# A two-layer graph network: results one VectorE step later, a reordered way to the edge places, and two MLP steps in opposite row halves

## The diff under test

Five things are edited. (1) The MLP's weight rows for the edge features are loaded twice, to partitions 0 to 63 and 64 to 127; step q's means are written to row half q, and both steps' first matmuls are issued one after the other with 64 rows each, into different banks. The pieces are ordered by quarter of the hidden layer and then by step. The zero filling of the padding goes. (2) VectorE's normalization of pair 6 moves from ahead of the counts to behind the start places. (3) The hidden products of pair 7 move to between the steps that make the start places; its means are made before. (4) In the dense stage a near tile's result moves from step 7 to step 0 of the next tile, and a dense tile's from step 6 to 7. (5) The sums of the next near tile begin two steps later, and no two fall in one step.

```diff
-        free = (finish[-1] + 1) * ST + 1 if finish else 0
+        free = (finish[-1] + 1) * ST + 3 if finish else 0
         for c in range(GC):
-            quad_step.append(max(fetch_step[(g * GC + c + 1) * WS - 1] + LANDED, free))
+            quad_step.append(max([fetch_step[(g * GC + c + 1) * WS - 1] + LANDED, free] + [n + 1 for n in quad_step[-1:]]))
...
+        def hidden_bank(q, k, own):
+            return bank[(4 + q, 4 + q - 2 * k, 4 + k)[own]]
...
-                sp.dma_start(w1a[0:FE, :], w1[0:FE, :]).then_inc(s_w, 16)
+                for q in range(2):
+                    sp.dma_start(w1a[q * FE:(q + 1) * FE, :], w1[0:FE, :]).then_inc(s_w, 16)
...
             # scalar engine, after the edge stage
-                h1(BODIES - 1, 0)
-                sd_of(BODIES - 1, 1)
-                h1(BODIES - 1, 1)
...
-            layer0(BESIDE)
+            hidden(BESIDE, 0)
+            hidden(BESIDE, 1)
+            h1(BESIDE - 1, 0)
+            sd_of(BESIDE - 1, 1)
+            h1(BESIDE - 1, 1)
+            for q in range(2):
+                sd_of(BESIDE, q)
+            for q in range(2):
+                h1(BESIDE, q)
...
             # tensor engine
-            def hidden(i, q, k, b, own=0):
+            def hidden(i, k, b, q, own=0):
+                cols = slice((2 * k + b) * P, (2 * k + b + 1) * P)
+                if q == 0:
+                    qs = range(1 if own == 2 else 2)
...
+                    for e in qs:
+                        pe.matmul(hidden_bank(e, k, own)[:, b * NM:(b + 1) * NM], w1a[e * FE:(e + 1) * FE, cols],
+                                  aggn[e * FE:(e + 1) * FE, e, :], start=True, stop=False)
...
                 u = 2 * i + q
-                pe.matmul(o, w1a[:, cols], aggn[:, q, :], start=True, stop=False)
                 for h in range(DH):
-                    ins = pe.matmul(o, w1b[:, h, cols], h0T[:, bass.ds(2 * u, 2), h, :], start=False, stop=(h == DH - 1))
+                    ins = pe.matmul(hidden_bank(q, k, own)[:, b * NM:(b + 1) * NM], w1b[:, h, cols],
+                                    h0T[:, bass.ds(2 * u, 2), h, :], start=False, stop=(h == DH - 1))
...
-            pieces = [(hidden, q, k, b) for q in range(2) for k in range(2) for b in range(2)]
+            pieces = [(hidden, k, b, q) for k in range(2) for b in range(2) for q in range(2)]
...
+            part_hidden(0, 0)
+            part_hidden(0, 1)
             pe.wait_ge(s_acc, 1)
             counts_by_node(4 * (BESIDE + 1), T).then_inc(s_cntp, 1)
+            part_hidden(1, 0)
             pe.wait_ge(s_cnt, 1)
...
+            part_hidden(1, 1)
             pe.wait_ge(s_totb, 1)
...
-            layer0(BESIDE)
+            inverses(BESIDE + 1)
+            for q in range(2):
+                all_outer(BESIDE, q)
...
             # vector engine
-                ln1(BODIES - 1, 0)
-                low_part(BODIES - 1, 0)
-                x1_stats(BODIES - 1, 1)
-                ln1(BODIES - 1, 1)
-                low_part(BODIES - 1, 1)
...
             dve.tensor_scalar(startu[:, :], bank[0][:, 0:DB], float(E - SL), None, ALU.min).then_inc(s_start, 1)
+            ln1(BESIDE - 1, 0)
+            x1_stats(BESIDE - 1, 1)
+            low_part(BESIDE - 1, 0)
+            ln1(BESIDE - 1, 1)
+            low_part(BESIDE - 1, 1)
...
-                        if t > 0 and s == 6:
+                        for g in ended:
+                            if s == 0:
+                                result(DT + g, place[DT + g], 2, g or None, bank[7])
+                        if t > 0 and s == 7:
                             result(t - 1, place[t - 1], 1 - par, (t - 1) // 2 or None, bank[5 - par])
-                        for g in ends:
-                            if s == 7:
-                                result(DT + g, place[DT + g], 2, g or None, bank[7])
```

More of the change, by code:

```diff
@@ L125, in gnn_kernel @@
     assert TF % XL == 0 and XPARTS * SPAN == U - 1 and XL == 2 * SPAN and XPARTS == BODIES - 1 and FE == 64 and NP >= N + WIN
-    assert finish[-1] < DT and len(order) == TN and max(fetch_step) < STEPS - ST and T == TN + 1 and DB % KB == 0 and CB == U and BC * KEYS <= 512
+    assert finish[-1] < DT - 1 and len(order) == TN and max(fetch_step) < STEPS - ST and T == TN + 1 and DB % KB == 0 and CB == U and BC * KEYS <= 512
     assert KEY0 == BESIDE + 1 and PAUSES[-1] == KB - 1 and E < 2 ** 24 and GR <= P and GB * GR <= 512
@@ L462, in load_weights @@
                     sp.dma_start(b1T[:, :], b1.rearrange("(h p) -> p h", p=P)).then_inc(s_w, 16)
-            sp.wait_ge(s_zero, 2)
+            sp.wait_ge(s_zero, 1)
             load_x(0)
@@ L535, in _ @@
             pool.memset(xr[:, TF:T, :], 0.0).then_inc(s_zero, 1)
-            pool.memset(w1a[:, :], 0.0).then_inc(s_zero, 1)
             pool.memset(viol[:, :], 0.0)
@@ L569, in _ @@
             pool.memset(acc[:, :], 0.0).then_inc(s_const, 1)
-            pool.memset(aggn[:, :, :], 0.0)
             pool.wait_ge(s_idx_act, CH)
@@ L581, in _ @@
             with pool.If(in_windows(pool)):
-                pool.wait_ge(s_w, 8 * 16)
+                pool.wait_ge(s_w, 9 * 16)
                 loop(pool, add_b2, 0, U)
@@ L665, in _, with hidden @@
                 roots(part)
[L668 to L672, removed]
+            def hidden(i, k, own=0):
+                for q in range(1 if own == 2 else 2):
+                    if k == 0 and later(i):
+                        act.wait_ge(s_outp[q], i)
                     act.wait_ge(s_hidp[q], 2 * i + k + 1)
                     for b in range(2):
-                        ins = act.activation(hids[:, q, 2 * k + b, :], bank[4 + k - 2 * q * own][:, b * NM:(b + 1) * NM],
+                        ins = act.activation(hids[:, q, 2 * k + b, :], hidden_bank(q, k, own)[:, b * NM:(b + 1) * NM],
                                              ACT.Relu, bias=b1T[:, 2 * k + b:2 * k + b + 1])
@@ L778, in _ @@
                 any_layer0(0)
-                loop(act, any_layer0, 1, BESIDE)
+                loop(act, any_layer0, 1, BESIDE - 1)
+                hidden(BESIDE - 1, 0)
+                hidden(BESIDE - 1, 1)
+                sd_of(BESIDE - 1, 0)
             def copy_keys(n):
@@ L792, in layer0 @@
             def layer0(i, n=None):
-                hidden(i, 0)
+                hidden(i, 0, own=1)
                 hidden(i, 1, own=1)
@@ L802, in layer0 @@
                     copy_places(n)
-            layer0(BESIDE)
+            hidden(BESIDE, 0)
[7 more added lines that the diff above has]
+                h1(BESIDE, q)
             for n in range(NK - 1):
                 layer0(KEY0 + n, n)
-            hidden(U // 2 - 1, 0)
+            hidden(U // 2 - 1, 0, own=1)
             hidden(U // 2 - 1, 1, own=1)
@@ L812, in _ @@
             copy_places(NK - 1)
-            hidden(U // 2, 0)
+            hidden(U // 2, 0, own=2)
+            hidden(U // 2, 1, own=2)
             def copy_counts(t, par, s):
@@ L933, in edge_sums @@
                 return ins
-            def hidden(i, q, k, b, own=0):
-                u = 2 * i + q
[L939 to L952, removed]
-                pe.matmul(o, w1a[:, cols], aggn[:, q, :], start=True, stop=False)
+            def hidden(i, k, b, q, own=0):
[3 more added lines that the diff above has]
+                    for e in qs:
+                        if b == 0:
+                            if k == 0:
+                                if not later(i):
+                                    pe.wait_ge(s_const, 2)
+                                pe.wait_ge(s_agg[e], i + 1)
+                            if own or k == 1 or later(i):
+                                pe.wait_ge(s_hids[e], 2 * i + (k - (own > 0)))
+                    for e in qs:
+                        pe.matmul(hidden_bank(e, k, own)[:, b * NM:(b + 1) * NM], w1a[e * FE:(e + 1) * FE, cols],
+                                  aggn[e * FE:(e + 1) * FE, e, :], start=True, stop=False)
+                    if k == 0 and b == 0:
+                        pe.wait_ge(s_h0T, 2 * i + len(qs))
+                u = 2 * i + q
                 for h in range(DH):
-                    ins = pe.matmul(o, w1b[:, h, cols], h0T[:, bass.ds(2 * u, 2), h, :], start=False, stop=(h == DH - 1))
+                    ins = pe.matmul(hidden_bank(q, k, own)[:, b * NM:(b + 1) * NM], w1b[:, h, cols],
+                                    h0T[:, bass.ds(2 * u, 2), h, :], start=False, stop=(h == DH - 1))
                 if b == 1:
@@ L959, in outer @@
             def outer(i, q, t, half):
-                if t == 0 and half == 0:
-                    if later(i):
+                if t == 0:
+                    if half == 0 and later(i):
                         pe.wait_ge(s_x1[q], i)
-                    pe.wait_ge(s_hids[q], 2 * i + 2)
+                    pe.wait_ge(s_hids[q], 2 * i + 1 + half)
                 for b in range(half * HB // 2, (half + 1) * HB // 2):
@@ L969, in outer, with all_hidden @@
                     ins.then_inc(s_outp[q], 1)
```

(36 more changed lines are left out.)

## What the kernel has to compute

```python
def reference(x, src, dst, edge_attr_64, W1, b1, W2, b2, w_neigh, w_self, b_self):
    h = jnp.maximum(_layernorm(x), 0.0)
    agg = segment_sum(edge_attr_64, dst) / jnp.maximum(counts(dst), 1.0)[:, None]
    x = x + (jax.nn.relu(jnp.concatenate([agg, h], axis=1) @ W1 + b1) @ W2 + b2)
    h = jnp.maximum(_layernorm(x), 0.0)
    neigh = segment_sum(h[src], dst) / jnp.maximum(counts(dst), 1.0)[:, None]
    return x + h @ w_self.T + b_self + neigh @ w_neigh.T
```

## The kernel as it stood

| | before |
|---|---|
| time, median of 3 | 1185.54 us (1184.25 to 1187.23) |
| profiled execution, time / span | 1184.26 / 1182.5 us |
| TensorE matmul (PE) busy | 1111.2 us (94%) |
| VectorE (DVE) busy | 804.9 us (68%) |
| ScalarE (ACT) busy | 506.7 us (43%) |
| GpSimd (POOL) busy | 458.0 us (39%) |
| PE busy, 310 to 347.6 us | 37.35 of 37.60 us |
| PE busy, 347.6 to 362.2 us | 8.84 of 14.60 us, granted clock 0.66 |
| PE busy, 362.2 to 455 us | 92.80 of 92.80 us |
| PE busy, 479 to 1182 us | 684.07 of 703 us |

### Profiler output for the unedited kernel

One profiled execution on the slowest core, in us unless ns is written; L12 is line 12 of the kernel. 1 busy time (PEld: TensorE's weight loads), 2 busy tenths in 40 slices (PEclk: granted clock), 3 DMA queues, 4 the chain that ended last, 5 costly groups with the idle time before them and its releaser, 6 DMA issues.

```text
span 1182.5 us, 29871 instructions
## 1 busy us (share of the span) xinstructions
PE 1111.2 (94%) x11532; PEld 833.8 (71%) x11532; DVE 804.9 (68%) x1858; ACT 506.7 (43%) x973; POOL 458.0 (39%) x428
## 2 busy tenths in 40 slices
PE   3689999999998997899999999999999999999998
PEld 2677787778777886567667666766666666666665
DVE  6877878877872658766665666666666676666662
ACT  4445545333111555444444443444444444444451
POOL 3111111110004550556555554646555555565600
PEclk9899999999998999899999999999999999999999
DMA  7766655545561210222222222222222222222200
GB/s 247 233 198 198 192 157 161 162 149 158 172 211 46 75 53 33 65 79 77 75 77 74 80 78 72 77 74 75 77 75 79 76 77 73 77 77 72 82 10 18
DMA packets 69018, 122.29 MB, mean 103 GB/s; under 512 B 11206, under 2 KB 31386, under 8 KB 68892
## 3 DMA queue, kind: packets, MB, share of 16 engines
q1 hardware_dynamic: 51740, 75.12, 20.5%
q0 software_dynamic: 17152, 45.48, 13.4%
HBM read 107.61 MB, written 12.95 MB: 102 GB/s over the span
## 4 chain that ended last, share of the span: by engine, by line
PE 86%; DVE 6%; DMA 2%; DVEq 2%; issue 2%; ACT 2%; SPq 0%; ACTq 0%
PE bank L1175 34%; PE couples L1168 10%; PE couples L1008 9%; PE bank L1194 7%; PE bank L966 7%; PE bank L955 6%; PE bank L953 4%; PE bank L1206 2%; DMA kreg<-in_edge_attr_dram 2%; PE bank L1186 2%; PE couples L1013 2%; DVE oreg L1602 2%; PE couples L955 1%; PE couples L922 1%; PE couples L953 1%
## 5 line engine op out<-in xcount | busy, mean ns | idle before, releaser
L611 POOL DMA_INDIRECT wide<-h_table,aggn x324 | 364.4, 1125 | 318.3 <-PE couples L1168 281.1
L1175 PE MATMUL bank<-hreg,areg 128*128 128x512 f16 x1960 | 480.4, 382 | 0.0
L820 ACT ACTIVATE areg<-couples 128x784 bf16<-128x784 f32 x320 | 263.5, 824 | 376.1 <-PE couples L1168 376.1
L1175 PEld LDWEIGHTS bank<-hreg,areg 128*128 128x128 bf16 x1960 | 252.7, 144 | 99.7 <-issue 1.1
L1602 DVE TENSOR_TENSOR hids<-iota,kreg 128x1024 bf16<-128x1024 f16 x320 | 186.8, 625 | 51.9 <-PE couples L1168 50.5
L1602 DVE TENSOR_TENSOR oreg<-iota,kreg 128x1024 bf16<-128x1024 f16 x320 | 187.5, 627 | 39.6 <-PE couples L1168 39.3
L1008 PEld LDWEIGHTS couples<-oreg,kreg 128*64 128x64 f32 x3232 | 116.7, 141 | 64.7 <-issue 63.3
L1008 PE MATMUL couples<-oreg,kreg 128*64 128x48 f32 x3232 | 138.0, 230 | 21.1 <-DVE oreg L1355 14.5
L1355 DVE TENSOR_TENSOR oreg<-iota,wide 128x384 f32<-128x384 f32 x202 | 123.3, 611 | 4.4 <-issue 1.3
L579 POOL TENSOR_TENSOR xr<-xr,b2bc 128x512 f32 x25 | 33.2, 1329 | 225.7 <-ACT h0buf L701 225.7
L1168 PEld LDWEIGHTS couples<-oreg 128*128 128x128 bf16 x1280 | 70.6, 98 | 54.7 <-issue 22.1
(11 more groups left out here) (169 smaller groups left out, 1091.1 us busy)
## 6 DMA issues: line engine op xcount, KB each, us to landing
kreg<-in_edge_attr_dram SPq DMA_DIRECT2D x202, 256.0 KB, 2.8
h_table<-hreg SPq DMA_DIRECT2D x25, 256.0 KB, 2.4
xr<-in_x_dram SPq DMA_DIRECT2D x6, 1024.0 KB, 7.7
wide<-h_table,aggn POOLq DMA_INDIRECT x324, 3.0
out_dram<-hbuf SPq DMA_DIRECT2D x40, 128.0 KB, 1.7
wide<-in_L_gnn_W_dram SPq DMA_DIRECT2D x2, 512.0 KB, 8.9
out_dram<-h0buf SPq DMA_DIRECT2D x8, 128.0 KB
hreg<-in_dst_dram SPq DMA_DIRECT2D x1, 512.0 KB
```

Source lines behind the costliest of these rows:

```text
L611: pool.indirect_dma_start(near[:, n % RING, w, :], None, table, bass.IndirectOffsetOnAxis(ap=nearsrc[:, k:k + 1], axis=0)).then_inc(s_rows ...
L820: act.activation(step.rearrange("p (a k) -> p a k", a=2), cpl[s % 2][:, :, 0:BC * KEYS], ACT.Copy).then_inc(s_adj, 1)
L1175: ins = pe.matmul(bank[4 + par], adj[:, par, :, h], htab[:, h, :], start=(h == 0), stop=(h == TN - 1))
```

## Measured

Run time went down by 1.6%.

| | before | after |
|---|---|---|
| time, median | 1186.38 us (1184.25 to 1187.32) | 1166.38 us (1165.71 to 1169.21) |
| ratio | | 0.9843 (0.9828 to 0.9857) |
| span of the profiled execution | 1182.5 us | 1165.0 us |

A forecast was written before the change was run, and what follows sets the result against it. TensorE, busy 94% of the span, was taken to bound the kernel almost everywhere. Gains of 3 us (MLP), 7 us (way to the places) and 7 us (dense stage) sum to 17 us, giving 1168 us, range 1157 to 1177.

The forecast's parts named there:

- the MLP's row halves: MLP in the edge stage: one pass of two overlapping first matmuls hidden, 0.21 us a pair less 0.1 us; 28 pairs, 3 us.
- the way to the places: Last edge sums to pair 7's outer products: normalization moves behind the starts, 10.4 us of hidden products into the wait; 7 us.
- the dense stage: Dense stage: TensorE's waits for VectorE's one-hots behind a near tile's result go, nine times 0.81 us, or 7 us.
- one more change of tile shape: MLP pieces: a further change of tile shape costs 0.1 us a pair in the edge stage, 0.2 us in the place stage.
- The full overlap: MLP first matmuls: side case in which both passes overlap, not one, giving some 9 us more.
- the pairs: Place stage MLP: 16 pairs gain nothing, as 0.2 us for changes of tile shape offsets about 0.21 us hidden.
- the starts come 3 us later: Before the place stage: start indices some 3 us later, with two hidden quarters ahead of the counts and two between them.
- The later starts: Start indices before the place stage: coming some 3 us later, they were expected to be covered by slack in GpSimd's fetches.
- Nine waits of about 0.8 us: Dense stage: TensorE's 0.81 us wait after the result in VectorE's queue goes, nine times, or 7 us.
- the 0.62 us after the sums: Dense stage, per last-node tile: TensorE's 0.62 us wait for one-hots after the sums stays.
- The way to slower: Row halves fail to overlap, shape changes cost 6 us, later starts make keys late: 1191 us; chance of slower 0.05.

## Review

### Why the prediction was right in its total, and wrong in the size of its terms

The prediction was 1168 us, range 1157 to 1177, and the measured time is 1166.38 us, ratio 0.9843. It was a sum of three terms, 3 us from the MLP's row halves, 7 us from the way to the places and 7 us from the dense stage. The total was right; two terms were mis-sized and two smaller effects were missing, and that they largely cancel is luck.

**The main cause** is that TensorE, busy 94% of the span before, got less to do and fewer waits in three places of similar weight. Its span went from 1182.5 to 1165.0 us: 5.5 us from the edge stage, 6.8 us from the way to the places (from the last edge sums to the outer products of MLP pair 7), 4.9 us from the dense stage, 2.0 us from the start, and 1.7 us lost in the place stage. Undone one at a time, each of the three costs several microseconds: with 128-row matmuls for the edge features the kernel took 1174.16 us against 1166.07 us for the changed kernel beside it (0.9 us of that lies in the start); with the old way to the places it took 1171.4 us; with the old dense stage 1174.23 us (ratio 0.9911; its trace shows 6.2 us in the stage).

**Row halves: the mechanism was right, the size was off.** It was predicted that one of the two passes (instructions) of an f32 matmul would run beside the other step's, 0.21 us a pair, less 0.1 us for one more change of tile shape. The four matmul instructions of a pair in opposite halves run two and two and take 0.63 us; with both steps in the same half they take 1.06 us, and that kernel took 1187.45 us (ratio 1.0022). So both passes overlap, 0.43 us. The change of shape was undersized too: a piece had 0.21 us beside its matmuls' 1.28 us, the first of the two pieces now has 0.41 us, so one more change costs 0.20 us and not 0.1. The net is 2.75 us for two pieces against 2.98 us, 0.23 us, or 6.4 us for the 28 pairs of the edge stage; the trace shows that stage shorter by 5.5 us, and four more traces of kernels with this edge stage by 5.4 to 7.1 us, where 3 were forecast. The full overlap, taken as a side case worth 9 us more, came, but the shape changes took half of it. "TensorEngine Tiling (Array Packing)" of the Trainium skill, under Key Properties, says that a change of tiling mode, unlike a change of tile, drains TensorE; the 0.2 us for each further change agree with it. "TensorE: Matmul & The Clock Gate" of the Trainium skill, Part 3, says that matmuls in different row groups run concurrently; the 0.63 us here, against 1.06 us in one row half, agree with that.

**Place stage: right for the pairs, but the single step was forgotten.** The pairs gained next to nothing, as forecast: 2.56 us a quarter against 2.59 us, since two changes of shape, 0.39 us together, are extra there. The last step has no partner: its quarters take 1.69 us instead of 1.30 us, 1.6 us lost, nearly all of the 1.7 us by which this stage grew.

**Way to the places: right, with one price too low and the clock left out.** The forecast was that hidden products of 10.4 us move from behind the start places into the wait for them, that the starts come 3 us later, and that 7 us remain. The part from the last edge sums to pair 7's outer products went from 26.2 to 19.5 us. With the old way in the changed kernel it took 25.3 us again, and the whole kernel 1171.4 us. The starts came 5.4 us later after the last sums, not 3; 1.6 us of that is a granted clock of 0.50 (1.2 GHz) that fell on the first moved products. Before, the clock was 0.50 on the first products behind the starts, after TensorE had mostly idled, and cost 1.8 us there. So 10.4 + 1.8 - 5.4 = 6.8 us: the two clock terms, which the forecast did not have, nearly cancel, and that is luck of these two traces. In a second trace of the changed kernel the low clock cost less, the starts came 4.1 us later and the part took 18.2 us. The later starts stayed harmless, as was said, because the fetches had slack: one wait of 0.5 us for keys, and the place stage only 0.7 us longer than with the old way.

**Dense stage: right on the waits, wrong on the sum.** The forecast was 7 us. Nine waits of about 0.8 us behind a near tile's result were to vanish. Eight did: the one-hot waits from 482 us on fell from 13.9 us in 17 to 5.6 us in 9, and the 0.62 us after the sums stayed. Each was worth 0.16 us more than its idle time, 1.3 us in all: 2.50 us from a row of seven dense matmuls to the couples behind it became 1.53 us, without 0.81 us of idle time. But the prediction gave the spacing of the near sums (no two in one step) no price. Each sum that stands alone costs 0.43 us and each that joins a bunch 0.22 us less than that; the change took 15 out of bunches, 3.3 us. And the low clock at the start of the stage happened to cost 1.4 us more in the changed kernel's trace, over work that is the same. 8.3 + 1.3 - 3.3 - 1.4 = 4.9 us, by which the stage shrank; 6.3 us of it are the change's own. With several sums allowed in one step again and all else changed, the kernel took 1160.68 us with the same waits of 5.6 us: the spacing was not needed for the gain.

**Start: missed.** Without the two zero fillings on GpSimd TensorE's first transposes begin 0.9 us earlier (at 13.35 us and not at 14.27).

**Not slower.** The way to slower assumed that the row halves would not overlap and that changes of shape would then cost 6 us; they do overlap. In the kernel in which they could not, the edge stage took 6.1 us and the place stage 7.8 us more than before, and although it had the other gains it was slower than before by 0.22%: without the overlap the risk was twice what was forecast.

**What the clock explains, and what stays open.** With the old dense stage in the changed kernel that stage took 723.7 us, where the kernel before had 722.5 us, and with several near sums in one step it shrank by 5.4 us, of which that accounts for 4.4. Both differences lie in the start of the stage, which is the same work in all: 32.9 us before, 34.3 us changed, 34.1 us with the old dense stage and 33.1 us with the sums in bunches, according to how much of it ran at a granted clock of 0.50. Behind that start, the old order takes 689.6 us in both kernels. Three things stay open. The results' place on VectorE and the later start of the near sums were only ever put back together; that the vanished waits stood right behind a result speaks for the first, and no run shows it alone. TensorE idles 1.7 us ahead of the moved hidden products (0.3 us in a second trace) without a cause in the profile. And the first MLP matmul starts at 70.5 us in one trace of the changed kernel and at 72.8 us in another, so that of the 2.0 us at the start only the 0.9 us are put down to the change.

### What to carry to other kernels

Two f32 matmuls of 64 rows in opposite row halves cost as much as one (0.43 us here), but each further change of tile shape costs about 0.2 us: pair them where a border is there anyway, put as many of one shape together as the banks allow, and leave a matmul without a partner at 128 rows (quarters of 1.30 us and not 1.69). On an engine that works through its list in order, an operation whose input is still to come belongs one step later, behind the work that the bound engine needs next. And where an engine of the critical path waits for a chain of small steps, fill the wait with its own later work, and check that what starts later because of it has slack. When two traces are compared stage by stage, compare the granted clock in the same stretch first: here it moved single stages by over 1 us with the work unchanged.

### What the runs showed that had not been expected

The two passes of both f32 matmuls overlap: their four instructions ran two and two, the second two starting 0.3 us after the first. A granted clock of 0.50 cost 1.8 us in the way to the places before the change and 1.6 us after it, and at the start of the dense stage 1.4 us more in one trace of the changed kernel than in the kernel before. A bunch of four 32-column near sums, 16 instructions, costs 1.08 us where four single ones cost 1.72 us. And without two zero fillings on GpSimd, of 0.52 us each at the start, TensorE's first transposes begin 0.9 us earlier.
